# The last stage of a two-layer graph network, in the order of block ranks, with no barrier ahead of it

### What does this kernel compute?

```python
h = relu(layernorm(x));  x = x + L0(h, src, dst)          # mean over neighbours, two dense layers
h0 = relu(layernorm(x))
h_raw = h0 @ W.T + b
h = h_raw / norm(h_raw) * sigmoid(h0 @ mag_w.T + mag_b) * 1.5
scores = h[src] @ a_s + h[tgt] @ a_t
mx = maximum(segment_max(scores, tgt), -1e9)
ex = exp(scores - mx[tgt]);  se = segment_sum(ex, tgt)
agg = segment_sum(h[src] * (ex / (se[tgt] + 1e-10))[:, None], tgt)
u = h + agg
p = tanh(norm(u)) * u / norm(u)
x = x + where(norm(p) > 0.95, p * 0.95 / (norm(p) + 1e-8), p)
```

### Which lines change?

- `own_rows` in DRAM takes the place of `mid`. For each partition it holds, by rank of the block, 256 values of `h` and 256 of the residual. In the first layer's block work ScalarE's queue stores the residual there, and `h` a second time besides the store into `table1`.
- `acc`, `number` and `recv` are kept by rank, not by block, so the block's number is read in fewer places; the matmul that spread the blocks' edge offsets is gone.
- The last group's softmax is worked out among the visits of the group before it, as for the others.
- The last stage is in the same program block, with no barrier ahead. It goes by parts of 8 ranks (11 parts, then 4, 4 and 2). GpSimd gathers the maxima right after its last row gather. The loads of parts lie in the ring: the first two start when the products of visit 1632 are done, the third after 1649, the fourth after 1660; a load has 16 KB in one piece on each partition. The output is stored block by block (128 KB) instead of by 7 blocks.
- VectorE's small operations of a part are put between the combinations and finishes of its neighbours.

```diff
-    mid = dram("mid", (BLOCKS * P, D))
+    own_rows = dram("own_rows", (P, BLOCKS * 2 * D))
...
-            nc.tensor.matmul(psum[5][:, 0:BLOCKS], ones[0:BLOCKS, :], weighed[0:BLOCKS, :], start=True, stop=True)\
...
-                own.step(nc.vector.tensor_scalar(voff[:, 0, :], vk[:, :, 2], float(ACW), None, ALU.mult))
+                own.step(nc.vector.tensor_scalar(voff[:, 0, :], vk[:, :, 0], float(ACW), -float(ACW), ALU.mult, ALU.add))
...
-                b = block_number(act, k)
-                act.dma_start(mid[bass.ds(b * P, P), :], midb[q]).then_inc(s_mst[q], 16)
+                act.dma_start(own_rows[:, bass.ds(k * (2 * D) + D, D)], midb[q]).then_inc(s_mst[q], 16)
...
+                act.dma_start(own_rows[:, bass.ds(k * (2 * D), D)], yb[q][:, 0:D]).then_inc(s_tst[q], 16)
...
-                b = block_number(dve, k)
-                edges = acc[:, bass.ds(b * ACW + D, 1)]
+                edges = acc[:, bass.ds(k * ACW + D, 1)]
...
-            r = g // SLOTS
-            visits(r, 0, g, 0, None)
-            softmax(r, 1, g + 1)
-            visits(r, 1, g + 1, 1, None)
+            visits(g // SLOTS, 0, g, 0, (g // SLOTS, 1, g + 1))
...
             for u in range(2):
-                act.dma_start(visit_max[VISITS:VISITS + GV, :], ones[0:GV, :]).then_inc(s_maxw[u], 16)
+                v = (GROUPS - 2) * GV if u == 0 else VISITS
+                act.dma_start(visit_max[v:VISITS + GV, :], ones[0:VISITS + GV - v, :]).then_inc(s_maxw[u], 16)
                 act.wait_ge(s_maxw[u], 16)
             softmax(0, 0, 0)
-            one_ahead(act, visits, softmax)
-            for u in range(2):
-                act.wait_ge(s_maxw[u], GROUPS // 2 * 16 + 16)
+            one_ahead(act, visits)
+        LAST_EDGES = 7
         def dve_gather1(dve):
...
+        SIZES = [8] * 11 + [4, 4, 2]
+        STARTS = [sum(SIZES[:f]) for f in range(len(SIZES) + 1)]
+        PARTS = 4
+        NF = len(SIZES)
+        PW = 8 * 2 * D
+        assert STARTS[-1] == BLOCKS and SIZES[-1] == 2
+        PART_AT = [PLACES // 2 * RW, PLACES // 2 * RW + PW, 0, PW]
+        BEHIND = [(GROUPS - 2) * GV, (GROUPS - 2) * GV, (GROUPS - 1) * GV, VISITS]
...
+        def pool_last(pool):
+            column = visit_max.rearrange("v (e o) -> (v e) o", o=1)
+            pool.wait_ge(s_dl, LAST_EDGES)
+            for f in range(NF):
+                behind = min(STARTS[f + 1] - 1 + LAG, GROUPS)
+                pool.wait_ge(s_maxw[0], (behind + 1) // 2 * 16 + 16)
+                pool.wait_ge(s_maxw[1], behind // 2 * 16 + 16)
+                if f >= PARTS:
+                    pool.wait_ge(s_top[f % PARTS], of_part(f - PARTS) * 16)
+                for k in range(STARTS[f], STARTS[f + 1]):
+                    pool.indirect_dma_start(top[:, k:k + 1], None, column,
+                                            bass.IndirectOffsetOnAxis(last_edge[:, k:k + 1], 0))\
+                        .then_inc(s_top[f % PARTS], 16)
+        def sp_last(sp):
+            def load(f):
+                sp.dma_start(part[f % PARTS][:, 0:SIZES[f], :],
+                             own_rows[:, STARTS[f] * 2 * D:STARTS[f + 1] * 2 * D].rearrange("p (j c) -> p j c", c=2 * D))\
+                    .then_inc(s_hm[f % PARTS], 16)
+            sp.wait_ge(s_win, WH * GROUPS)
+            for f in range(PARTS):
+                sp.wait_ge(s_prod1, BEHIND[f])
+                load(f)
+            for f in range(NF):
+                for j in range(SIZES[f]):
+                    k = STARTS[f] + j
+                    b = block_number(sp, k)
+                    n = LAST_ROWS if k == LAST else P
+                    sp.wait_ge(s_o3, k + 1)
+                    sp.dma_start(out[bass.ds(b * P, n), :], part[f % PARTS][0:n, j, D:2 * D]).then_inc(s_ow[f % PARTS], 16)
+                if f >= 1 and f + PARTS - 1 < NF:
+                    sp.wait_ge(s_ow[(f - 1) % PARTS], of_part(f - 1) * 16)
+                    load(f + PARTS - 1)
+            for f in range(NF - PARTS, NF):
+                sp.wait_ge(s_ow[f % PARTS], of_part(f) * 16)
+        def act_last(act):
+            def guards(f):
+                act.wait_ge(s_gm, f + 1)
+                nc.scalar.activation(guard[:, ranks(f)], guard[:, ranks(f)], ACT.Exp).then_inc(s_ge, 1)
+            guards(0)
+            for f in range(NF):
+                for j in range(SIZES[f]):
+                    k = STARTS[f] + j
+                    act.wait_ge(s_comb, k + 1)
+                    nc.scalar.activation(sq_junk[j], part[f % PARTS][:, j, 0:D], ACT.Square, accum_out=norm[:, k:k + 1])\
+                        .then_inc(s_sq, 1)
+                if f + 1 < NF:
+                    guards(f + 1)
+                act.wait_ge(s_clip, f + 1)
+                nc.scalar.activation(norm[:, ranks(f)], norm[:, ranks(f)], ACT.Ln).then_inc(s_an3, 1)
+                act.wait_ge(s_an3, f * 2 + 1)
+                nc.scalar.activation(norm[:, ranks(f)], norm[:, ranks(f)], ACT.Exp, scale=0.5).then_inc(s_an3, 1)
+                act.wait_ge(s_an3, f * 2 + 2)
+                nc.scalar.activation(fac[:, ranks(f)], norm[:, ranks(f)], ACT.Tanh).then_inc(s_tanh, 1)
+        def dve_last(dve):
+            own = Chain(dve, s_vf)
...
+            def combine(f, j):
+                k = STARTS[f] + j
+                h = part[f % PARTS][:, j, 0:D]
+                nc.vector.scalar_tensor_tensor(h, acc[:, k * ACW:k * ACW + D], inv[:, k:k + 1], h, ALU.mult, ALU.add)\
+                    .then_inc(s_comb, 1)
+            def finish(f, j):
+                k = STARTS[f] + j
+                m = part[f % PARTS][:, j, D:2 * D]
+                nc.vector.scalar_tensor_tensor(m, part[f % PARTS][:, j, 0:D], fac[:, k:k + 1], m, ALU.mult, ALU.add)\
+                    .then_inc(s_o3, 1)
+            dve.wait_ge(s_acc1, VISITS + HOT)
+            guard_sums(0)
+            guard_limits(0)
+            guarded_sums(0)
+            shifted(0)
+            inverses(0)
+            scales(0)
+            for f in range(NF + 1):
+                if f < NF:
+                    n = SIZES[f]
+                    own.wait()
+                    dve.wait_ge(s_hm[f % PARTS], (f // PARTS + 1) * 16)
+                    for j in range(n):
+                        combine(f, j)
+                        if f >= 1:
+                            if j == min(2, n - 1):
+                                over_norms(f - 1)
+                            if j == min(3, n - 1):
+                                over_lengths(f - 1)
+                            if j == min(4, n - 1):
+                                excesses(f - 1)
+                            if j == min(5, n - 1):
+                                cuts(f - 1)
+                            if j == min(6, n - 1):
+                                factors(f - 1)
+                else:
+                    over_norms(f - 1)
+                    over_lengths(f - 1)
+                    excesses(f - 1)
+                    cuts(f - 1)
+                    factors(f - 1)
+                n = SIZES[f - 1] if f >= 1 else 1
+                if f >= 1:
+                    own.wait()
+                for j in range(n):
+                    if f >= 1:
+                        finish(f - 1, j)
+                    if f + 1 < NF and j == min(1, n - 1):
+                        guard_sums(f + 1)
+                    if f + 1 < NF and j == min(2, n - 1):
+                        guard_limits(f + 1)
+                    if f < NF and j == min(3, n - 1):
+                        clips(f)
+                    if f + 1 < NF and j == min(4, n - 1):
+                        guarded_sums(f + 1)
+                    if f + 1 < NF and j == min(5, n - 1):
+                        shifted(f + 1)
+                    if f + 1 < NF and j == min(6, n - 1):
+                        inverses(f + 1)
+                    if f + 1 < NF and j == min(7, n - 1):
+                        scales(f + 1)
...
+                pool_last(pool)
...
```

More of the change, by code:

```diff
@@ L129, in build_program @@
         smaller = in_acc(BLOCKS)
-        weighed = in_acc(BLOCKS)
         ranked = in_acc(BLOCKS + 1)
@@ L197, in build_program @@
         number = sb("number", [P, BLOCKS])
-        shift_edge = sb("shift_edge", [P, BLOCKS])
-        last_edge = shift_edge[:, :].bitcast(i32)
+        last_edge = sb("last_edge", [P, BLOCKS], i32)
         freed_at = sb("freed_at", [1, 2 * BLOCKS], i32)
@@ L452, in pe_setup @@
             nc.tensor.matmul(psum[4][0:1, 0:BLOCKS], pidx[0:BLOCKS, :], ranked[0:BLOCKS, 1:BLOCKS + 1],
-                             start=True, stop=True)
-            nc.tensor.matmul(psum[5][:, 0:BLOCKS], ones[0:BLOCKS, :], weighed[0:BLOCKS, :], start=True, stop=True)\
-                .then_inc(s_from_pe, 1)
+                             start=True, stop=True).then_inc(s_from_pe, 1)
             pe.wait_ge(s_to_pe, TO_PE["visit steps"])
@@ L605, in ranks @@
                 own.step(nc.vector.tensor_scalar(ranked[0:NB, :], iota_m1[0:NB, :], col(6), None, ALU.is_equal))
```

(217 more changed lines are left out.)

2 lines of the change are left out of this document (removed).

### What did one profiled run look like?

One profiled execution on the slowest core, in us unless ns is written; L12 is line 12 of the kernel. 1 busy time (PEld: TensorE's weight loads), 2 busy tenths in 40 slices (PEclk: granted clock), 3 DMA queues, 4 the chain that ended last, 5 costly groups with the idle time before them and its releaser, 6 DMA issues. The chain is left out here.

```text
span 4294.3 us, 81761 instructions
## 1 busy us (share of the span) xinstructions
PE 2953.8 (69%) x9817; PEld 1899.4 (44%) x9817; DVE 2674.6 (62%) x9416; ACT 1789.0 (42%) x5295; POOL 3091.5 (72%) x3264
## 2 busy tenths in 40 slices
PE   2377777777777777677647777777776677667640
PEld 2255545454554554454424444444443444344420
DVE  7666666666666666565536666556655565556568
ACT  4122222222121122111247666666666666656556
POOL 3577777777777777777477777777777777777745
PEclk8687888888788788787768787778778777877765
DMA  7444444444444444444344444444444444444439
GB/s 254 152 132 134 132 131 135 136 130 136 131 131 132 134 130 132 130 131 130 90 109 109 111 110 111 110 110 110 110 111 110 110 110 110 110 109 110 110 111 265
DMA packets 352809, 547.49 MB, mean 127 GB/s; under 512 B 153916, under 2 KB 248039, under 8 KB 352355
## 3 DMA queue, kind: packets, MB, share of 16 engines
q0 software_dynamic: 154080, 413.45, 36.0%
q1 hardware_dynamic: 135522, 63.54, 5.9%
q10 hardware_dynamic: 62784, 66.45, 4.7%
HBM read 487.37 MB, written 57.39 MB: 127 GB/s over the span
## 5 line engine op out<-in xcount | busy, mean ns | idle before, releaser
L875 POOL DMA_INDIRECT ring<-table,idx_st x3126 | 2960.7, 947 | 1054.8 <-issue 901.1
L1233 DVE TENSOR_TENSOR acc<-acc,bank 128x257 f32 x1660 | 700.3, 422 | 524.4 <-PE bank L1144 448.2
L1694 DVE SCALAR_TENSOR_TENSOR acc<-acc,fcol,bank 128x257 f32 x1660 | 795.6, 479 | 240.0 <-PE bank L1478 120.3
L1144 PE MATMUL bank<-ring,onehot 128*128 x1760 | 645.5, 487 | 328.8 <-DVE onehot L1241 149.7
L1478 PE MATMUL bank<-ring,onehot 128*128 x1664 | 647.5, 512 | 44.1 <-DVE acc L1694 23.1
L1478 PE MATMUL bank<-ring,extra 128*128 x1656 | 633.3, 505 | 31.2 <-DVE acc L1694 25.6
L1535 ACT ACTIVATE work<-iota,loc_st 128x128 f32<-128x128 f32 x1660 | 634.0, 387 | 25.6 <-issue 9.6
L1144 PE MATMUL bank<-ring,extra 128*128 x1560 | 529.0, 443 | 116.9 <-DVE onehot L1241 71.7
L1144 PEld LDWEIGHTS bank<-ring,onehot 128*128 128x128 f32 x1760 | 366.6, 233 | 515.4 <-issue 484.6
L1542 ACT ACTIVATE onehot<-work,wcol,nwcol 128x128 f32<-128x128 f32 x832 | 401.0, 482 | 136.1 <-DVE acc L1694 128.9
L1542 ACT ACTIVATE extra<-work,wcol,nwcol 128x128 f32<-128x128 f32 x828 | 399.2, 482 | 116.9 <-DVE acc L1694 109.7
(11 more groups left out here) (289 smaller groups left out, 2954.4 us busy)
## 6 DMA issues: line engine op xcount, KB each, us to landing
ring<-table,idx_st POOLq DMA_INDIRECT x3126
table<-work ACTq DMA_DIRECT2D x98, 129.0 KB
ring<-in_x SPq DMA_DIRECT2D x14, 896.0 KB, 6.8
table<-ring ACTq DMA_DIRECT2D x14, 896.0 KB, 4.1
mid<-work ACTq DMA_DIRECT2D x98, 128.0 KB
ring<-table SPq DMA_DIRECT2D x14, 896.0 KB, 9.6
ring<-mid SPq DMA_DIRECT2D x14, 896.0 KB, 7.5
work<-table ACTq DMA_DIRECT2D x97, 128.0 KB
```

The costliest lines, as they stand in the source:

```text
L875: pool.indirect_dma_start(ring[:, at:at + width], None, table, bass.IndirectOffsetOnAxis(idx_st[k][:, i:i + 1], 0)).then_inc(signal, 16)
L1144: nc.tensor.matmul(psum[VB[(k + i) % VIS]][:, 0:ACW], hot_of(k, i), ring[:, bass.ds(at, ACW)], start=True, stop=True).then_inc(s_prod0, 1)
L1233: nc.vector.tensor_tensor(at, at, psum[VB[(k + i) % VIS]][:, 0:ACW], ALU.add).then_inc(s_acc0, 1)
L1694: nc.vector.scalar_tensor_tensor(at, at, fcol[u][:, i:i + 1], psum[VB[(k + i) % VIS]][:, 0:ACW], ALU.mult, ALU.add).then_inc(s_acc1, 1)
```

### How fast was the old version?

| | |
|---|---|
| median of three runs | 4293.49 us |
| the profiled execution's own time | 4296.05 us |
| its span | 4294.3 us |
| busy: PE, DVE, ACT, POOL | 2953.8 us (69%), 2674.6 us (62%), 1789.0 us (42%), 3091.5 us (72%) |
| row gathers of both layers, line 875 on POOL | x3126, 2960.7 us, mean 947 ns |
| share of the DMA engines in a slice, most of the first layer / last slice | 4 tenths / 9 tenths |
| DMA rate in the last slice, mean of the span | 265 GB/s, 127 GB/s |

### What was expected?

The prediction took the DMA engines to bound the end of the kernel: next load near 4150 us, then 28.6 MB in 96 us at 299 GB/s, plus 4 us for the last part and store, gives 4250 us, range 4232 to 4270.

### What happened to the run time?

Faster: a run takes 0.87% less time than it did.

The changed kernel takes 4256.9 us (median of four runs, 4255.19 to 4257.99) against 4294.0 us before: ratio 0.9913, 95% interval 0.9901 to 0.9924, so 37 us less. The profiled execution took 4257.2 us, its span is 4255.4 us.

A forecast was written before the change was run, and what follows sets the result against it.

The forecast's parts named there:

- early gathering of the maxima: Last stage: GpSimd's maxima go out from about 4094 us and end near 4220, ahead of VectorE; no separate gain given.
- cold start: Old last stage: GpSimd stood idle for 44.18 us before the maxima; 98 take 98.4 us plus 29.0 us of issue.
- The softmax of the last group, put among visits: Before the last visit: of 10.8 us between additions, 8 come back, so the last visit ends near 4129 us.
- Loads ahead of the last addition: Before the last visit ends: four parts, 8.4 MB, are loaded from about 4108 us.
- The idle DMA until the next load: Last stage: with no part free, DMA waits until the first stores, near 4141 us, and the next load, near 4150.
- The DMA as bound from there on: Last stage after about 4150 us: about 28.6 MB left take 96 us at 299 GB/s; VectorE alone would end near 4236.
- 299 GB/s when it runs: Old last stage: DMA rate from 38.49 MB in 129 us of full work, 81.6% of 158 us.
- 4 us for the last part and its store: End of the last stage: 4 us after the DMA's 96 us, putting the end at 4250 us.
- these loads beside VectorE's work: Last stage: ScalarE's two table loads of 1.28 us a part stay under VectorE's passes and small operations.
- The feared cost: First layer: extra stores delay 1563 gathers by 0.04 us each, 62 us, giving about 4312 us; slower end 0.03.

### Why was the prediction right, and which terms were off?

The forecast was 4250 us, 44 us less; measured were 4256.9 us, 37 less. A part below is 8 of the blocks in order of rank, 2.1 MB to load and 1.05 MB to store; the stage is the time from VectorE's last addition to the end of the span.

- **The main cause of the measured gain is the early gathering of the maxima.** GpSimd takes 128 to 130 us for the 98 of them, in the kernel before as in the one after. After the change it starts at 4092.7 us, behind its last row gather, instead of 4138.6 us. With the maxima alone held back to the last addition, the changed kernel took 4289.2 us: 32 of the 37 us were gone, and the stage took 157.5 us again, against 126.7 with the change and 157.1 before. The prediction said that they would end near 4220 us, ahead of VectorE; the last was issued at 4221.4 us, and VectorE waited for none of them. But it gave them no price: it named the DMA engines as what bounds the old stage from its start, and the maxima only as a cold start. The trace before shows otherwise for the first 50 us. Until 4188.4 us, when the maxima of the fifth of the 14 groups landed, most of the chain that ended last was GpSimd's gathers, their issue and their landing, and for 20 us the DMA had little to do:

```profile
4150.00:4160.00 10.00, 0.00 (x0) 0.00 (x0) 5.37 (x21) 4.12 (x19) 7.65 (x8) 0.50 0.36 99
4160.00:4170.00 10.00, 0.00 (x0) 0.00 (x0) 9.22 (x34) 5.65 (x20) 7.77 (x8) 0.50 0.15 46
```

  In the changed kernel with late maxima the DMA moved 158 GB/s for 69 us, because VectorE had to wait and freed no part. The 32 us are what late maxima cost the changed kernel. What early maxima alone would give the kernel before was not run; VectorE's waits for them there add up to 18.5 us.
- **The softmax of the last group, put among visits**, was forecast at 8 us. Alone in the kernel before it gave 8 us (ratio 0.9981, 0.9971 to 0.999). Right. The two runs need not add up to 37, as 32 is what one step's absence costs and 8 what the other gives by itself.
- **Loads ahead of the last addition** were forecast to start at about 4108 us; they started at 4108.6. Their share is small: with all of them held until the last products the kernel took 4263.0 us, 6 us more, in a stage longer by 7.6 us. With the maxima late and these loads early the stage was as long as before, so without ready maxima they gave nothing that shows.
- **The idle DMA until the next load**, forecast to end at 4150 us, ended at 4153.3 (+3 us): the load was issued behind 16 stores. Issued behind 12, in a run with the load among the stores, it started at 4150.7 us.
- **The DMA as bound from there on** fits the runs, its rate was mis-sized. "299 GB/s when it runs", read from the old stage, became 316 GB/s over the 70 us of full parts. 28.0 MB were left at 4153.3 us (66 blocks to load, 82 to store), not 28.6: 89 us at 316 GB/s, not 96 (-7 us, 5 of them by the rate). Moving the load ahead by four stores left the pace at 9.9 us a part and the rate at 317 GB/s. The alternative, that a better order of the queue would make the steady part faster, found no support, though the queue in that run still waited 10.5 us for stores to land. Pieces of 16 KB in place of 1 KB changed the pace from 10.45 to 9.93 us a part, and the kernel's time by less than its interval (4260.3 us with 1 KB).
- **"4 us for the last part and its store"** was the term that failed: 89 us from 4153.3 is 4242, and the span ended at 4255.4, 13 us later (+9 us). The forecast let the DMA run at its full rate to the last part; but the parts of 4, 4 and 2 ranks leave it at 195 GB/s over the last 32 us, and the end is a chain of small steps. This is read from the trace; no run changed the sizes of the parts. The chain that ended last, in order of time (start us, us, what):

```profile
4233.16 5.24 DMA ring<-own_rows
...
4238.50 1.28 DVE ring L1915 x3
...
4242.79 1.28 ACT L1841
...
4244.31 1.28 ACT L1843
...
4247.23 1.67 DVE ring L1921 x4
...
4249.23 1.28 ACT L1843
...
4252.13 0.48 DVE ring L1921
```

  The last two parts' norms each go through Ln and Exp, and ScalarE loads its tables for both; three of the four loads, 3.8 us, lie on this chain. The forecast had put these loads beside VectorE's work, where they cost nothing. The Trainium skill, page "ScalarE: Activation LUTs", section "What ACT_TABLE_LOAD costs", gives about 1283 ns for one; the trace agrees with 1283 ns.
- The three terms, +3, -7 and +9 us on 4250, give 4255, the span's end, as they must, since the last is what was left over. That the -7 takes back much of the +12 is luck. The forecast also took the span's end for the measured time, which in the profiled execution is 1.8 us more.
- **The feared cost did not come.** 12.8 MB of extra stores in the first layer were to slow its gathers at worst by 62 us. The second layer's first row gather started 2.4 us sooner than before (2137.3 against 2139.7 us), and the first layer's 1563 row gathers have a mean of 950 ns against 948. The change also takes some work out of the first layer, so what the stores cost by themselves is not shown; it is under what the rest gained.

### What carries over to other kernels?

Look for what an engine does slowly and could do early: here a queue of small gathers that takes 128 us cost 32 us when it began 40 us later, and in the last stage the other improvements showed nothing until it moved. Price such a supply line by its pace per part against the pace of its user (here 10.4 us for 8 maxima, 7.5 us for VectorE's part), also where another engine shows the fullest busy share: a mean share over the stage hid that its first 50 us had another limit. When DMA throughput bounds the middle, the ends are left to gain: the first load's place in the queue and the fixed steps of the last small parts.

### What did the runs show of the hardware that was not expected?

A full DMA share is not one rate. The old stage at a share of 1.00 (4200 to 4260 us) moved 286 GB/s; the new one at 0.92 moves 316. Loads without stores beside them differ by their pieces. With nothing of the visits beside them, first the kernel before, in pieces of 1 KB, then the changed kernel with its loads held until the last products, in pieces of 16 KB:

```profile
4140.00:4144.00 4.00, 0.00 (x0) 0.00 (x0) 0.00 (x0) 0.00 (x0) 3.08 (x4) 0.50 1.07 355
```

```profile
4128.00:4134.00 6.00, 0.00 (x0) 0.00 (x0) 1.38 (x4) 0.86 (x5) 4.48 (x6) 0.51 0.99 407
```

355 against 407 GB/s, both at a full share. Among the visits the rates are lower: 318 GB/s at a share of 1.01 in the changed kernel with pieces of 1 KB put back,

```profile
4113.00:4119.00 6.00, 5.61 (x26) 3.29 (x24) 4.87 (x17) 4.74 (x15) 4.48 (x6) 1.00 1.01 318
```

and 377 GB/s at 0.90 in the changed kernel (4110 to 4116 us). The windows are short, 4 to 6 us. Beside stores of 128 KB, whose rows are 1 KB in either kernel, little of that is left: 300 and 316 GB/s over 70 us and more. The Trainium skill, page "DMA: Bandwidth & Descriptors", section "Measured (HBM→SBUF, 128 partitions, SWDGE, issued from GpSimd)", has 341 GB/s for transfers of 1 MB and 425 for 16 MB; loads of 2 MB in long pieces, from another queue, lie between the two here.
